# Neighbour maxima over two PSUM banks at a time, and another split of the banks in the pool stage

### Which function is being tuned?

```python
def reference(x, adj, ...):
    # one pre-norm block per layer; adj is 4096 x 4096 of 0 and 1, x is 4096 x 128
    def _graph_pool(out, adj):          # maximum over the neighbours of each node
        neg = jnp.finfo(out.dtype).min
        def body(_, adj_blk):
            masked = jnp.where(adj_blk[:, :, None] != 0, out[None, :, :], neg)
            return (None, jnp.max(masked, axis=1))
        _, blocks = jax.lax.scan(body, None, adj.reshape(N // BLOCK, BLOCK, N))
        return blocks.reshape(N, out.shape[-1])

    def _L0_gnn_ref(input, adj, weight, bias):
        h = input @ weight
        out = jnp.maximum(adj @ h + bias, 0.0)
        return _graph_pool(out, adj)

    def _L1_gnn_ref(input, adj, weight):
        support = adj @ input
        return jnp.concatenate([input, support], axis=1) @ weight
    ...
    h = jnp.maximum(_layernorm(x, axis=-1), 0.0)
    x = x + _L0_gnn_ref(h, adj, L0_gnn_weight, L0_gnn_bias)
    h = jnp.maximum(_layernorm(x, axis=-1), 0.0)
    x = x + _L1_gnn_ref(h, adj, L1_gnn_weight)
    h = jnp.maximum(_layernorm(x, axis=-1), 0.0)
    x = x + _L2_gnn_ref(h, adj, L2_gnn_W)
    h = jnp.maximum(_layernorm(x, axis=-1), 0.0)
    x = x + _L3_gnn_ref(h, adj, L3_gnn_W1, L3_gnn_b1, L3_gnn_W2, L3_gnn_b2, 1, 4)
    return x
```

### What does the change do?

Products are still written bank by bank, but a semaphore is raised once for two adjacent banks, and VectorE reduces both in one instruction (eight column blocks, 1024 elements a partition). There are two such pairs. A tile's row sets are then 5 gathered and 4 reduced, and the tree works on 4, 2, 1 and 1 of them in place of 6, 3, 2 and 1. Triangle products use two banks in place of four and run two chunks ahead. The remaining two banks, `psT` and `psW`, belong to the transposes and weight products of the next layer and to the overflow records. The small steps of VectorE and the copies of the next tile's indices are placed anew between the four pairs of a tile, and GpSimd's pauses follow the pair count.

```diff
--- before.py
+++ after.py
@@ -36,7 +36,7 @@
 MAIN = 5
 PAUSE = 3
 OVER = LIST - MAIN
-FIRSTS = 8
+FIRSTS = 4
 BASE = 9
 SELF = 7
 BLANKS = 1024
@@ -185,13 +185,13 @@
         piece = panel[:, :, :, :].rearrange("p q b i -> p (q b i)").rearrange("p (c q n) -> p c q n", c=NG, q=G)
 
 
-        bank = [ctx.enter_context(nc.psum_tensor(f"bank{i}", [P, 512], F32)) for i in range(8)]
+        bank_pair = [ctx.enter_context(nc.psum_tensor(f"banks{i}", [P, 2, 512], F32)) for i in range(4)]
+        bank = [bank_pair[i // 2][:, i % 2, :] for i in range(8)]
         psT, psW = bank[6], bank[7]
         pool_bank = [bank[0], bank[1], bank[4], bank[5]]
+        pool_pair = [bank_pair[0][:, :, :], bank_pair[2][:, :, :]]
         psV = psT
-        tri_bank = [bank[2], bank[3], bank[6], bank[7]]
-        aux_bank = (pool_bank[0], pool_bank[3])
-        over_ps = pool_bank[0][:, 0:NG * (OVER + 1)]
+        over_ps = psW[:, 2 * P:2 * P + NG * (OVER + 1)]
         sq_junk = bank[4][:, :].rearrange("p (q f) -> p q f", q=G)
 
 
@@ -315,14 +315,6 @@
 
 
 
-        AUX_FROM, AUX_TO = 24, 26
-
-        def first_bank(n, peeled):
-
-            if peeled or n < AUX_FROM:
-                return pool_bank[n % 4]
-            return pool_bank[(n + 1) % 4] if n < AUX_TO else pool_bank[(n + 3) % 4]
-
         class Count:
 
             def __init__(self, base):
@@ -502,21 +494,21 @@
             pe.wait_ge(s_const, 8)
             pe.wait_ge(s_w0, 16)
 
-            def aux_transposes(s, g, to=psT):
+            def aux_transposes(s, g):
 
                 pe.wait_ge(s_norm, g + s * NG + 1)
                 if s:
                     pe.wait_ge(s_side, 1 + (g if s == 1 else NG if s == 2 else g + NG))
                 for q in range(G):
-                    i = pe.transpose(to[:, q * P:(q + 1) * P], hn[:, q, :], ident[:, :])
+                    i = pe.transpose(psT[:, q * P:(q + 1) * P], hn[:, q, :], ident[:, :])
                 i.then_inc(s_hTp, 1)
 
-            def aux_products(s, g, to=(psW, psV)):
+            def aux_products(s, g):
 
                 pe.wait_ge(s_hT, g + s * NG + 1)
                 pe.wait_ge(s_gsc, g + SPLIT_OF_PREP[s] * NG + 1)
                 ws = {0: ["W0"], 1: ["W1b", "W1a"], 2: ["W2"], 3: ["W31", "W32"]}[s]
-                for w, o in zip(ws, to):
+                for w, o in zip(ws, (psW, psV)):
                     for q in range(G):
                         i = pe.matmul(o[:, q * P:(q + 1) * P], hT[:, q * P:(q + 1) * P], W[w][:, :],
                                       start=True, stop=True)
@@ -582,7 +574,7 @@
                     pe.wait_ge(s_load[q], 16 * (g + 1))
                 pe.wait_ge(s_first, 8 * (g * G + q) + c + 1)
                 pe.sem_inc(waited["pe"], 1)
-                pe.matmul(tri_bank[c % 4][:, :], tri[:, :],
+                pe.matmul(bank[2 + c % 2][:, :], tri[:, :],
                           panel[:, q, c * BPB:(c + 1) * BPB, :].rearrange("p b i -> p (b i)"),
                           start=True, stop=True).then_inc(s_tri, 1)
 
@@ -601,57 +593,33 @@
             pe.matmul(psT[0:1, 1:1 + NG], longest[:, 0:1], ident[0:NG, 0:NG], start=True, stop=True)
             pe.matmul(psT[0:1, 1 + NG:1 + 2 * NG], longest[:, 1:2], upto[:, :], start=True, stop=True
                       ).then_inc(s_missing, 1)
-            pe.wait_ge(s_flag, 1)
-            tri_chunk(0, 0, 2)
-            tri_chunk(0, 0, 3)
 
             pparts = parts_of[1]
 
-            def bank_free(g, n, peeled):
-
-                if peeled or AUX_TO + 4 <= n or 4 <= n < AUX_FROM:
-                    m = n - 4
-                elif n < 4:
-                    m = min(n - 3, -1) if n < 3 else -1
-                elif n < AUX_TO:
-                    m = n - 3
-                elif n < AUX_TO + 2:
-                    m = n - 2
-                elif n == AUX_TO + 2:
-                    pe.wait_ge(s_gsc, g - 1 + 2 * NG + 2)
-                    return
-                else:
-                    pe.wait_ge(s_side, g + 1)
-                    return
-                pe.wait_ge(s_fp_used, 8 * g * G + m + 5)
-
-            def firsts(g, q, last, c0=0, c1=NT // BPB, peeled=False):
+            def firsts(g, q, last, c0=0, c1=NT // BPB):
 
                 t = g * G + q
                 for c in range(c0, c1):
-                    n = q * (NT // BPB) + c
-                    pe.wait_ge(s_first, 8 * t + c + 5)
-                    bank_free(g, n, peeled)
-                    if peeled and n == NT // BPB:
-                        pe.wait_ge(s_over_idx, 2 + 3)
+                    pe.wait_ge(s_first, 8 * t + c + 3)
+                    pe.wait_ge(s_fp_used, 4 * t + c // 2 + 1)
                     pe.sem_inc(waited["pe"], 1)
                     for b in range(BPB):
                         j = c * BPB + b
                         for k in range(3):
-                            i = pe.matmul(first_bank(n, peeled)[:, b * P:(b + 1) * P], first[:, q % 2, j, :],
+                            i = pe.matmul(pool_bank[c % 4][:, b * P:(b + 1) * P], first[:, q % 2, j, :],
                                           pparts[:, j, k * FE:k * FE + F], start=(k == 0), stop=(k == 2))
-                    i.then_inc(s_fp, 1)
-                    if c + 4 < NT // BPB:
-                        tri_chunk(g, q, c + 4)
+                    if c % 2:
+                        i.then_inc(s_fp, 1)
+                    if c + 2 < NT // BPB:
+                        tri_chunk(g, q, c + 2)
                     elif q + 1 < G:
-                        tri_chunk(g, q + 1, c + 4 - NT // BPB)
+                        tri_chunk(g, q + 1, c + 2 - NT // BPB)
                     elif not last:
-                        tri_chunk(g + 1, 0, c + 4 - NT // BPB)
+                        tri_chunk(g + 1, 0, c + 2 - NT // BPB)
 
             def overflow_records():
 
                 pe.wait_ge(s_sel, 1)
-                pe.wait_ge(s_fp_used, 4 + 5)
                 for g in range(NG):
                     for q in range(G):
                         for k in range(2):
@@ -662,17 +630,15 @@
 
             def pool_turn(g, first_group, last):
                 for q in range(3):
-                    firsts(g, q, last, peeled=first_group)
+                    firsts(g, q, last)
                     if first_group and q == 0:
                         overflow_records()
                 if not first_group:
-                    pe.wait_ge(s_fp_used, 8 * g * G + AUX_FROM - 4 + 5)
-                    aux_transposes(1, g - 1, aux_bank[0])
-                firsts(g, 3, last, 0, 2, first_group)
+                    aux_transposes(1, g - 1)
+                firsts(g, 3, last, 0, 2)
                 if not first_group:
-                    pe.wait_ge(s_fp_used, 8 * g * G + AUX_FROM - 1 + 5)
-                    aux_products(1, g - 1, (aux_bank[1], aux_bank[0]))
-                firsts(g, 3, last, 2, NT // BPB, first_group)
+                    aux_products(1, g - 1)
+                firsts(g, 3, last, 2)
             pe.wait_ge(s_parts, 2 * NG)
             pool_turn(0, True, False)
             with pe.Fori(1, NG - 1) as g:
@@ -728,8 +694,8 @@
                     product(u, g, 3, ps, NT - 8, NT)
                     aux_products(s, g - 1)
 
-            pe.wait_ge(s_fp_used, 8 * NT + 4)
-            pe.wait_ge(s_first, 8 * NT + 4)
+            pe.wait_ge(s_fp_used, 4 * NT + 2)
+            pe.wait_ge(s_first, 8 * NT + 2)
             layer(2, 1, 2)
             layer(3, 2, 3)
 
@@ -835,7 +801,7 @@
         @block.scalar
         def _(act):
             act.wait_ge(s_const, 8)
-            for s, k in ((s_panel, 2), (s_first, 4), (s_side, 1), (s_keyrow, 8)):
+            for s, k in ((s_panel, 2), (s_first, 2), (s_side, 1), (s_keyrow, 8)):
                 act.sem_inc(s, k)
 
 
@@ -844,13 +810,13 @@
                 act.wait_ge(s_mv, n + 1)
                 act.activation(std[:, :], mv[:, :, 1], ACT.Sqrt, bias=eps_ln[:, 0:1]).then_inc(s_std, 1)
 
-            def hT_of(s, g, of=psT):
+            def hT_of(s, g):
                 act.wait_ge(s_hTp, g + s * NG + 1)
-                act.activation(hT[:, :], of[:, :], ACT.Relu).then_inc(s_hT, 1)
-
-            def side_of(s, g, of=psV):
+                act.activation(hT[:, :], psT[:, :], ACT.Relu).then_inc(s_hT, 1)
+
+            def side_of(s, g):
                 act.wait_ge(s_hw, g + s * NG + 1)
-                act.copy(grp(side, g), of[:, :].rearrange("p (q f) -> p q f", q=G)).then_inc(s_side, 1)
+                act.copy(grp(side, g), psV[:, :].rearrange("p (q f) -> p q f", q=G)).then_inc(s_side, 1)
 
             def part0(u, g):
                 act.wait_ge(s_gsc, g + u * NG + 2)
@@ -917,7 +883,7 @@
                     act.wait_ge(s_tri, 8 * t + c + 1)
                     act.sem_inc(waited["act"], 1)
                     act.activation(first[:, q % 2, c * BPB:(c + 1) * BPB, :].rearrange("p b i -> p (b i)"),
-                                   tri_bank[c % 4][:, :], ACT.Relu, saturate=False).then_inc(s_first, 1)
```

(123 more changed lines are left out.)

### What does the profiler show before the change?

The page is one execution under the profiler, slowest core; times in us unless marked ns, Lnnn a source line. Parts: engine busy times, 40 slices in busy tenths (PEclk is TensorE's granted clock), DMA queues, the critical chain, the costliest instruction groups (busy, mean ns, idle before and its releaser), DMA issues.

```text
span 1759.1 us, 37046 instructions
## 1 busy us (share of the span) xinstructions
PE 1562.9 (89%) x11423; PEld 1026.9 (58%) x11433; DVE 1275.6 (73%) x3508; ACT 701.0 (40%) x1113; POOL 577.8 (33%) x816
## 2 busy tenths in 40 slices
PE   3699999968888888999979999699999999889894
PEld 3467767647777677566646666578544434345552
DVE  5399999988999999555557666242599999944443
ACT  2334444425555555033332223466455555610000
POOL 2423223337777777011010001233000000047765
PEclk9999999988999999999999999899999999999997
DMA  4467777732433333222213223144100000034441
GB/s 156 172 253 266 286 272 289 289 144 88 124 113 100 114 100 114 83 96 89 90 44 124 83 89 114 54 132 126 36 1 6 6 12 6 6 102 145 139 152 48
DMA packets 97578, 205.11 MB, mean 117 GB/s; under 512 B 10912, under 2 KB 61728, under 8 KB 89328
## 3 DMA queue, kind: packets, MB, share of 16 engines
q1 hardware_dynamic: 73008, 172.58, 28.6%
q0 software_dynamic: 11840, 25.52, 5.1%
q10 hardware_dynamic: 12672, 6.29, 1.2%
HBM read 178.13 MB, written 26.21 MB: 116 GB/s over the span
## 4 chain that ended last, share of the span: by engine, by line
PE 47%; DVE 22%; issue 16%; POOL 8%; DMA 2%; ACT 2%; DVEq 1%; POOLq 1%; SPq 1%; ACTq 0%
PE bank L687 17%; PE bank L556 7%; PE bank L755 6%; DVE partsA L2063 6%; POOL gath L1385 5%; PE bank L641 4%; PE bank L822 4%; DVE cand L1526 2%; DVE gath L1659 2%; PE bank L561 2%; PE bank L541 2%; PE bank L521 2%; DMA gath<-last_features,idx_now 1%; PE bank L585 1%; PE bank L511 1%
## 5 line engine op out<-in xcount | busy, mean ns | idle before, releaser
L687 PE MATMUL bank<-partsB,panel 128*128 128x387 bf16 (+1 forms) x2048 | 355.5, 334 | 28.1 <-DVE agg L1460 14.1
L687 PEld LDWEIGHTS bank<-partsB,panel 128*128 128x128 fp8e4 x2048 | 202.7, 99 | 176.6 <-issue 31.1
L822 PE MATMUL bank<-wide,partsA 128*128 128x512 f32 x512 | 263.2, 596 | 6.9 <-ACT rows L1104 4.9
L641 PE MATMUL bank<-partsB,first 128*128 128x128 bf16 x3072 | 222.8, 222 | 38.0 <-DVE gath L1659 20.8
L1526 DVE MAX8 cand<-bank 128x8 f32<-128x128 f32 x1024 | 217.1, 279 | 41.1 <-POOL found L1213 21.7
L641 PEld LDWEIGHTS bank<-partsB,first 128*128 128x128 fp8e4 x3072 | 195.4, 99 | 82.9 <-issue 64.6
L556 PE MATMUL bank<-partsA,panel 128*128 128x387 bf16 x1024 | 217.4, 335 | 23.6 <-DVE cand L1526 14.3
L889 ACT ACTIVATE panel<-bank 128x1024 fp8e4<-128x1024 bf16 x128 | 130.9, 1024 | 174.7 <-PE bank L541 174.7
L1302 POOL DMA_INDIRECT gath<-pool_features,idx_now x160 | 162.8, 1018 | 55.2 <-issue 46.1
L1104 ACT COPY rows<-bank 128x512 f32<-128x512 f32 x256 | 133.4, 613 | 116.2 <-DVE partsA L2079 87.6
L1659 DVE TENSOR_REDUCE gath<-bank 128x128 f32<-128x512 f32 x256 | 173.0, 681 | 8.5 <-PE bank L641 8.4
(11 more groups left out here) (274 smaller groups left out, 2165.8 us busy)
## 6 DMA issues: line engine op xcount, KB each, us to landing
rows<-in_adj SPq DMA_DIRECT2D x64, 1024.0 KB, 7.3
panel<-adjT_panels SPq DMA_DIRECT2D x128, 512.0 KB
adjT_panels<-panel SPq DMA_DIRECT2D x32, 512.0 KB, 2.9
panel<-adjT_panels SPq DMA_DIRECT2D x64, 256.0 KB, 2.9
gath<-pool_features,idx_now POOLq DMA_INDIRECT x160
overflow_maxima<-wide POOLq DMA_DIRECT2D x1, 2048.0 KB, 18.4
pool_features<-gsc ACTq DMA_DIRECT2D x8, 256.0 KB, 2.3
rows<-overflow_maxima SPq DMA_DIRECT2D x8, 256.0 KB, 2.9
```

Source lines behind the costliest of these rows:

```text
L641: i = pe.matmul(first_bank(n, peeled)[:, b * P:(b + 1) * P], first[:, q % 2, j, :], pparts[:, j, k * FE:k * FE + F], start=(k == 0), stop= ...
L687: i = pe.matmul(bank[q][:, 0:3 * w], panel[:, q, j, :], of_block if w < FE else parts_of[u][:, j, :], start=(j == 0), stop=(j == NT - 1))
L822: pe.matmul(o[:, :], zs[:, q % 2, :], zT[:, c * 512:(c + 1) * 512], start=True, stop=False)
```

### How long did it take before?

| what | value |
|---|---|
| median of 3 runs | 1759.29 us (1757.31 to 1764.4) |
| profiled execution | 1760.86 us, span 1759.1 us |
| PE busy | 1562.9 us (89%) |
| PEld (weight loads) busy | 1026.9 us (58%) |
| DVE busy | 1275.6 us (73%) |
| ACT busy | 701.0 us (40%) |
| POOL busy | 577.8 us (33%) |
| granted TensorE clock, mean | 0.968 |
| products of the pool stage | start 399.7 us, end 706.4 us |

### Faster or slower?

New time over old: 1.0082, so slower.

The changed kernel took 1774.47 us in the median (1771.3 to 1778.4), against 1759.28 us: a ratio of 1.0082, 95% interval 1.0069 to 1.0094, so 0.8% slower. The profiled execution took 1779.04 us with a span of 1777.3 us.

What follows compares the result with a forecast made beforehand. The prediction took VectorE and GpSimd as both nearly full in the 307 us pool stage, TensorE not. Its sum: 11 us less, 5 back for gathers, 2 back for uneven hand-overs, about 4 us faster: 1755 us, range 1743 to 1770.

Steps and rivals of the forecast that it cites:

- VectorE has less to do: Pool stage: reductions 18 us less over 128 pairs, tree 17 us less over 32 tiles; VectorE's demand from 284 to about 249 us.
- GpSimd leaves little room, at most 11 us: Pool stage: the gathers stay and GpSimd is nearly full, so at most 11 us of VectorE's saving reaches the end.
- 5 us back for later gathers: Pool stage: index copies come later in a tile, so gathers start later; about 5 us lost to waits on them.
- 0.07 us more a chunk: Triangle products on two banks: TensorE's 0.91 us per chunk becomes about 0.98; demand up 18 us to about 287, below 307.
- the way to the other side: Rival: two-deep triangle chain stalls TensorE at every ScalarE side job, some 2 us a group more, 1771 us; slower given 0.24.
- Separate banks for the next layer, about 1 us a group: Each group's last tile: waits removed, perhaps 1 us each; part returns as ScalarE's wait for the transposes.

### Why was the prediction wrong?

The forecast was 1755 us, 1743 to 1770; the kernel took 1774.47 us, a ratio of 1.0082 (1.0069 to 1.0094). The cause is the new order of VectorE's side steps, not the wider maxima or the new split of the banks, which with another order were 0.22% faster than before. Two steps were put too late in a tile. The step that failed is one that the sum left out: what it costs when VectorE's copy to `gsc`, the operand of the next layer that ScalarE casts between its one-hot passes, comes late.

These are the ratios to the kernel before, with either or both steps moved forward in the changed kernel, and their 95% intervals (the pairs of banks of a tile are counted 1 to 4; for the copy to `gsc` it is the group's last tile):

| | copy to `gsc` behind pair 3 | copy to `gsc` behind pair 2 |
|---|---|---|
| index copies behind pair 4 | 1.0082 (1.0069 to 1.0094; the change) | 1.0016 (1.0001 to 1.003) |
| index copies behind pair 2 | 1.0053 (1.0036 to 1.007) | 0.9978 (0.9967 to 0.9988) |

(In the lower row the tree steps moved with the index copies, and GpSimd's pause, its wait for a maximum before a tile's fourth gather, was put back as well.) The late copy to `gsc` costs 0.66% beside late index copies and 0.75% beside early ones, 12 to 13 us: that is the larger part. The late index copies, with tree steps and pause, cost 0.38% (7 us) beside an early copy to `gsc`; beside a late one it is 0.29% (5 us), at the edge of the noise. The two together make 1.04%, more than the whole loss.

1. **VectorE has less to do: right in the instructions, half as much in its busy time.** The forecast was 1.22 us for a reduction of 1024 elements, 18 us less in the reductions and 17 us less in the tree. Measured were 1.219 us, 17.1 us less in the reductions (173.0 to 155.9) and 17.1 us less in the tree (70.2 to 53.1). But VectorE's busy time in the stage fell from 284 to 267 us, not to 249. Durations of neighbours overlap: two reductions of 512 elements back to back took 1.28 us from the start of the first to the end of the second, not 2 x 0.681 = 1.36, so one of 1.22 saves 0.06 us and not 0.14. Over 128 pairs that is 8 us in place of 18; the rest of the difference was not traced.

2. **GpSimd leaves little room, at most 11 us: it fits, and is not proven.** With both steps moved forward, VectorE's busy time is 12 us lower than before in the stage (272.2 against 284.3), the stage is 6 us shorter (TensorE's next product starts at 701.3 us in place of 707.4) and the time is only 0.22% lower, ratio 0.9978 (0.9967 to 0.9988). GpSimd's busy time and 0.30 us for each of its instructions then make 295 of 303 us. No run made GpSimd faster.

3. **5 us back for later gathers: right in size in this kernel, but not in what drives it.** The late index copies cost 5 to 7 us by the table, although VectorE's waits for gathers rose by 14 us, from 11.9 to 25.9. In the kernel before, with only the tree steps and index copies moved late, the cost was far more: 1777.74 us, ratio 1.0087 (1.007 to 1.0104). There the waits summed to 14.7 us, little above 11.9, but reached 4.5 us in place of 2.3, and TensorE stood 4.28 us behind one of them. The forecast had the wait and not its uneven size. How late copies lengthen the waits is only partly seen. In the stall of 5.51 us, GpSimd had been idle 2.52 us for want of indices earlier in the group, and the last gather, which VectorE waited 3.53 us for, came behind work without a gap above 1 us. The total of that idleness decides nothing: GpSimd waited 19.0 us for indices with early index copies and a late copy to `gsc`, where VectorE waited 1.2 us for gathers, and 4.7 us with late index copies and an early copy to `gsc`, where VectorE waited 24.4 us. In every pair of runs the same 213 gathers also kept GpSimd busy longer with late index copies: 229.6 us against 217.9 in the kernel before, 221.7 against 215.8 and 225.1 against 216.8 in the changed one, with the copy to `gsc` late and early. Which of these weighs more stays open.

4. **The copy to gsc was missing from the sum: this is the step that failed.** ScalarE runs in order and casts the copied values between two one-hot passes. The change moved the copy from behind the third of eight chunks of the group's last tile to behind the sixth; in both kernels it stands behind a tree step that waits for gathers. ScalarE's wait for it rose from 2.9 us to 21.9 us in seven waits, the longest of 5.5 us; TensorE's wait for the one-hot passes behind it rose from 4.0 to 15.6 us. With the index copies early and this copy late, it was still 15.6 us of ScalarE's waiting and 26.2 us of TensorE's. With the copy forward too, they were 0.2 and 12.5 us. I had costed the side steps by their durations, which had not changed, and not by who waits for their results.

5. **Two triangle banks: a small cost, and for the wrong reason.** I reckoned 0.07 us more a chunk, for which no row was given, so 18 us more demand on TensorE, hidden under the stage's length. I named as the way to the other side a stall at every ScalarE job, 2 us a group, 1771 us. In the kernel before, two triangle banks alone gave 1765.0 us, ratio 1.0015 (1.0005 to 1.0025), about 3 us where the sum had nothing; TensorE's busy time rose by 9 us. That rival was half right: TensorE did stall behind ScalarE in the last tile of a group, by up to 5.5 us, but the stalls that were longer than before came at the one job that waits for VectorE, and with that job's copy forward the loss was gone although the two banks stayed. With two banks ScalarE has at most two chunks finished ahead where it had four, which should make the late copy dearer; a kernel with the late copy and four triangle banks wasn't tried, so the size of that interaction is open.

6. **Separate banks for the next layer, about 1 us a group, in part returned as ScalarE's wait: the first half fits.** TensorE had waited 5.0 us, six times, for the copy to `gsc` to free its bank, and this wait is gone. ScalarE's wait for the transposes did not grow: it fell from 31.4 to 14.6 us. These banks were not tried alone.

7. **The granted clock was not in the sum.** After the stall of 5.51 us TensorE's granted clock was 0.61 over the next 6 us, that is, in good part at 1.2 GHz in place of 2.4, and over the stage it was 0.96 where it had been 0.98. The Trainium skill, in "TensorE: Matmul & The Clock Gate", Part 1, "The HAM clock gate", says that the throttled state is the default one and that activity releases it; by that rule, the trace agrees: the clock fell in the stall (0.82 from 596 to 602 us), was 0.50 from 602 to 606 us and 1.00 again from 608 us, after the products had run again. The length of a stall alone did not tell whether the clock fell: after one of 2.80 us in the changed kernel it stayed at 1.00 over the next 3 us, after one of 2.79 us it was 0.72. What the clock adds to the loss is not shown; with early index copies and a late copy to `gsc` the stage had 0.98 as before, and the kernel was still 0.53% slower.

With both steps forward the kernel was about 4 us faster, as much as the forecast. That is in part luck: the forecast had 5 us for late index copies in it, and without them it would have been 9 us.

### What carries over to other kernels?

When a change moves small steps between large ones, follow each small step's result to the engine that waits for it, above all an in-order engine that also feeds the bottleneck; its duration says nothing of its cost. Put a copy that starts another engine's long work (here the indices of the gathers) as early as its buffer allows; moved late, with the tree steps before it, it cost 0.38% in one kernel and 0.87% in the other. Look at the longest waits beside what the buffers hold ahead, and not only at the sums. And when a wait could have been for two engines, check in the kernel which of them it needed: the profile names the one that came last.

### What did the runs show of the hardware?

Reading two adjacent PSUM banks in one strided reduction costs what the elements cost: 1.219 us for 1024 elements against 0.681 us for 512. Two VectorE reductions of 0.681 us each took 1.28 us back to back. After some idle stretches TensorE's clock was lower, after others of the same length it was not. After 2.83, 4.28 and 5.51 us its first twelve products of 128 columns took 1.44 us each time, against 0.86 at full clock, and so they did after 1.54 us with late index copies in the kernel before, where the granted clock was 0.50 over the next 3 us. After 2.32 us in the kernel before, and after 2.80 us in the changed one, they took 0.85. The issue of a gather kept GpSimd busy for 0.95 us in most cases and for up to 2.03 us in some.
